# One transformer layer on one core: small jobs moved to odd gaps, chunks of later batches earlier, tile rows scaled two tiles ahead

## Chip, cores and metric

The kernel runs on one core of one Trainium2 chip. The metric is device time in microseconds from the launch of the program to its end; less is better.

## What is computed

```python
xn = layernorm(x)                       # x: 4 batches, 1024 tokens, 128 features, f32
q, k, v = (lowrank(xn per head, U, V, b) for q, k, v)       # 8 heads of 16
attn = softmax(q @ k.T / 4) @ v         # per batch and head, 1024 x 1024 scores
z = layernorm(xn) * ln_w + ln_b
e = argmax(z @ router_w); s = sigmoid(max(z @ router_w))    # one of 8 experts
routed = (silu((z*s) @ gate_w[e]) * ((z*s) @ up_w[e])) @ down_w[e]
shared = (silu(z @ sh_gate) * (z @ sh_up)) @ sh_down        # 128 -> 256 -> 128
out = x + attn + xn + routed + shared
```

## The kernel before

**Attention sets the beat.** Tokens are cut into 8 chunks of 512 (two a batch) and heads into 8 groups of four (two a batch). For each group and half of its queries (a *half*, 16 in all) every score is computed twice: first as a 128x512 block whose row maxima VectorE takes (`block_of_scores` on TensorE, `row_max` on VectorE, 512 blocks in all), then transposed, with the negated maxima as three more rows of the contraction, so that ScalarE can take the exponential of two banks at once (`scores`, `exp`), and then times the values (`values`). One loop over *gaps* n from -48 to 512 writes all this out by hand on each engine. Gap n has block n+48; from gap 0 on, four gaps make one unit v: in its gaps 0 and 1 TensorE computes `scores` of unit v+1, in gaps 2 and 3 `values` of unit v. ScalarE issues an exponential at the start of every even gap. Blocks use two PSUM banks in turn, so block m waits until the maximum of block m-2 is taken (`a_max`).

**Everything else is a job.** All other work for TensorE stands in one PSUM bank, number 7, one job at a time: a job is written by TensorE at the end of gap n (`write_job`), which first waits until the job before it has been read (`misc_read`). ScalarE reads it in its own gap n, behind an exponential if n is even; VectorE reads it in its gap n+1, behind a row maximum. The kinds: `x` (transpose a normalised chunk), `q`, `k`, `v` (project it), `nm` (transpose the negated maxima of a half; ScalarE copies them to `NMT`, and the SP queue sends them with three DMAs into `QS`, on which the next half's `scores` wait through `nm_in`), `out` (transpose an attention output; VectorE divides), `gate`, `up`, `down` (shared expert, by chunk), and `tile` and `gu`, one pair for each of 39 tiles of 128 routed tokens: `tile` k computes the down projection of tile k-1 and transposes the scaled rows `XE` of tile k, `gu` k multiplies these by the expert's gate and up weights; ScalarE takes a tanh and VectorE two products.

**A planner at the top of the program** places the jobs (`NEED`, `fits`, `place`). `NEED[kind]` is how many gaps a job keeps to itself; `place` takes the first free gap from the one asked for. TILE0 is 86, and tiles follow each other 8.6 gaps apart.

**GpSimd** walks the same gaps. It splits the negated maxima in three parts (`finalize`), scatters the rows to their tiles by 32 indirect DMAs (`SCATTER_AT`), scales the rows of a tile (`scale_rows`, three instructions, then `xe_done`), normalises a chunk (`normalize`), adds its residual and bias (`residual`), and forms the remainders of q and k in three bfloat16 parts (`split_chunk`, `split_low`). **The SP queue** also walks the gaps and issues nearly all DMAs in that order: the rows of a tile (`load_rows`), its weights, the parts of a chunk (`store_parts`), their way back (`load_piece`), the negated maxima. An issue that must wait for a semaphore holds everything behind it.

Of the kernel before, what the change touches and what calls it, by code (L numbers as in the profile page):

```python
# [5 lines left out]
def build_kernel(nc, x, UqT, Vq, bq, UkT, Vk, bk, UvT, Vv, bv, ln_w, ln_b, router_w,  # L6
# [36 lines left out]

    NEED = {"tile": 2, "gu": 3, "gate": 3, "up": 2, "down": 2, "out": 2, "rank": 2, "q": 2, "k": 2, "x": 1, "v": 1, "z": 2, "nm": 1}
    taken, AT = {}, {}

    def fits(n, kind):
# [1 line left out]
                and all(NEED[taken[n - d][0]] <= d for d in range(1, 4) if n - d in taken))  # L51

    def place(n, kind, k):
        while not fits(n, kind):
            n += 1
        taken[n], AT[kind, k] = (kind, k), n
        return n
# [12 lines left out]
    for k in range(NS + 1):  # L70
        n = place(TILE0 + int(k * TILE_STEP), "tile", k)
        if k < NS:
            place(n + 3, "gu", k)
    for b, n in zip(range(1, B), (4, 100, 220)):
        for c in (G * b, G * b + 1):
            n = place(n, "x", c)
            n = place(max(n + 2, AT["k", c - 1] + 15 if c % 2 else 0), "q", c)
            n = place(n + 2, "k", c) + 10
        for c in (G * b, G * b + 1):
            place(4 * NU // B * (b - 1) + 3 if b > 1 else AT["k", c] + 2, "v", c)  # L80
# [8 lines left out]
    LOW_AT = {AT["k", c] + 6: c for c in range(2, NCH)}  # L89
    PARTS_AT = {AT["k", c] + 11: c for c in range(2, NCH)}  # L90
    XN_AT = {AT["x", c] - 8: c for c in range(2, NCH)}
    PIECE_AT = {}
    for g in range(2, NGRP):
        first = max(AT["k", g // G * 2 + 1] + 18 + 24 * (g % G), 4 * UPG * (g - 2) + 2)
# [18 lines left out]
    with ctx:  # L113
# [153 lines left out]
        def _(sp):  # L267
# [34 lines left out]
            def load_rows(k):  # L302
                sp.dma_start(XS[:, k % 2, :], slot_x[ds(k * P, P), :]).then_inc(xs_in[k % 2], 16)
# [13 lines left out]
            for n in range(-LEAD, NGAP + 1):  # L317
                kind, k = job(n - 2)
                if kind == "nm":
                    sp.wait_ge(misc_read, IX["nm", k] + 1)  # L320
                    b, g, qh = half_of(k)
                    for a in range(NPART):
                        sp.dma_start(QS[KR + a:KR + a + 1, k // 2 % NBUF, :, qh * CH:(qh + 1) * CH],
                                     NMT[a * HG:(a + 1) * HG, :]).then_inc(nm_in, 16)
                if kind == "gu" and k + 2 < NS:
                    sp.wait_ge(xe_done, k + 1)
                    load_rows(k + 2)
                    sp.wait_ge(misc_ps, IX["gu", k] + 1)
                    load_gate_up(k + 2)
                if kind == "tile" and k >= 1:  # L330
                    sp.wait_ge(misc_read, IX["tile", k] + 1)
                    sp.dma_start(slot_y[(k - 1) * P:k * P, :], YS[:, k % 2, :]).then_inc(ys_out[k % 2], 16)
                    if k + 1 < NS:
                        load_down(k + 1)
                if n == WEIGHTS:
                    sp.wait_ge(tile_expert, 1)
                    for k in range(2):
                        load_gate_up(k)
                        load_down(k)
                if n == AT["tile", 0] - 8:  # L340
                    sp.wait_ge(scat_out, 16 * NT)
                    load_rows(0)
                    load_rows(1)
                if n in PARTS_AT:
                    c = PARTS_AT[n]
                    sp.wait_ge(parts_done, c - 1)
                    for k in range(2):
                        store_parts(c, k, parts_out)
                if n in PIECE_AT:
                    g, piece = PIECE_AT[n]  # L350
                    if piece == 0:
                        sp.wait_ge(parts_out, 32 * 2 * (g // G))
                        if g >= NBUF:
                            sp.wait_ge(s_ps, 2 * UPG * (g - NBUF + 1))
                    load_piece(sp, g, piece)
# [11 lines left out]
        def _(pool):  # L367
# [111 lines left out]
            for n in range(-LEAD, NGAP + 3):  # L479
                done, first = divmod(n + LEAD, BPH)  # L480
                if first == 0 and 1 <= done <= NHALF_G:
                    finalize(done - 1)
                kind, k = job(n - 2)
                if kind == "out":
                    add_output(k)
                if n == AT["tile", 0] - 3:
                    pool.wait_ge(w_in, 16 * N_W)
                    scale_rows(0)
                if kind == "gu" and k + 1 < NS:
                    scale_rows(k + 1)  # L490
                if n in (-12, -8):
                    residual((n + 12) // 4)
                if n in XN_AT:
                    c = XN_AT[n]
                    if c >= 4:
                        pool.wait_ge(misc_ps, IX["x", c - 2] + 1)
                    else:
                        pool.wait_ge(xnT_ps, c - 1)
                    normalize(c, lambda j: XN[:, c % 2, j, :]).then_inc(xn_done, 1)
                    residual(c)  # L500
                if kind == "k":
                    split_chunk(k)
                if n - 2 in LOW_AT:
                    split_low(LOW_AT[n - 2])
                if n in SCATTER_AT:
                    t = SCATTER_AT[n]
                    if t == 0:
                        pool.wait_ge(place_done, 1)
                        pool.wait_ge(score_done, 1)
                        pool.wait_ge(zero_out, 32)  # L510
                    pool.indirect_dma_start(out=slot_x[:, :], out_offset=bass.IndirectOffsetOnAxis(ap=DSTI[:, t:t + 1], axis=0),  # L511
                                            in_=ZALL[:, t, :], in_offset=None).then_inc(scat_out, 16)
                if n in GATHER_AT:
                    t = GATHER_AT[n]
                    if n == GATHER:
                        for s in range(2):
                            pool.wait_ge(ys_out[s], 16 * ((NS + s) // 2))
                        pool.wait_ge(scat_out, 16 * NT)
                    pool.indirect_dma_start(out=ZALL[:, t, 0:D], out_offset=None, in_=slot_y[:, :],  # L519
                                            in_offset=bass.IndirectOffsetOnAxis(ap=DSTI[:, t:t + 1], axis=0)).then_inc(yg_in[t // TB], 16)  # L520
                if n in ADD_AT:
                    b = ADD_AT[n]
                    t = slice(b * TB, (b + 1) * TB)
                    pool.wait_ge(yg_in[b], 16 * TB)
                    pool.wait_ge(misc_read, IX["down", 2 * b + 1] + 1)
                    pool.wait_ge(o_done, min(4 * (b + 1), OUTS_BEFORE_ADD))
                    nc.gpsimd.tensor_tensor(RES[:, t, :], RES[:, t, :], ZALL[:, t, 0:D], ALU.add).then_inc(routed_add, 1)
# [564 lines left out]
```

## Time and profile before

| | us |
|---|---|
| time, median of 3 (lowest, highest) | 602.87 (601.43, 603.61) |
| profiled execution: its time | 603.23 |
| its span, first to last instruction | 601.5 |
| first block of scores; gap 0; last block | 39.3; 82.5; 563.6 |

VectorE runs one row maximum a gap, so the starts of line L732 date the gaps: the maximum of block n+48 belongs to gap n (gap 0 at 82.5 us, gap 80 at 170.1, gap 120 at 210.3, gap 400 at 496.9). Between gap 0 and the last block a gap takes 1.04 us in the mean ((563.6 - 82.5) / 463). A gap without a job takes 0.65 us. A matmul's end is modelled and its record overlaps the next, so starts say more than lengths. Granted clock 1.00 in the profile is 2.4 GHz and 0.50 is 1.2 GHz.

### The profile page before, as it was taken

To read this page: it belongs to the slowest core of one execution; us is meant where nothing else is said; L and a number is where in the kernel's file an instruction comes from. 1 tells how busy PE (TensorE), PEld (TensorE's weight loads), DVE (VectorE), ACT (ScalarE), POOL (GpSimd) and SP (SyncE) were. 2 spreads that over 40 slices of the span, in tenths; PEclk is the share of its full clock that TensorE was granted. 3 is DMA by queue.
4 is the path that set the end of the run, shared out by engine and by line. 5 is a ranking of instruction groups with operands and counts; after the bars stand their busy time and mean duration, and the time that the engine had idled before them with its cause. 6 is when DMAs were issued, how large, how long until landed. Compare 5 with 4: busy or idle time off the path is not lost.

```text
span 601.5 us, 23281 instructions
## 1 busy us (share of the span) xinstructions
PE 542.4 (90%) x10092; PEld 296.5 (49%) x10092; DVE 426.9 (71%) x812; ACT 361.7 (60%) x526; POOL 248.2 (41%) x381
## 2 busy tenths in 40 slices
PE   7749999899989979999999999999999999999994
PEld 2315534445455545555555555655655555555341
DVE  4856688877788656687788776787788787777600
ACT  1482146745466755775667667756565666555683
POOL 5380283376574442422262462331212212154862
PEclk8859899999999989999999999999999999999998
DMA  6476000261432132233542241443432221011151
GB/s 149 137 243 153 2 3 2 72 187 55 130 87 65 49 107 71 59 116 117 144 128 70 59 124 52 135 127 106 121 99 78 58 58 46 16 35 28 33 147 45
DMA packets 62522, 52.80 MB, mean 88 GB/s; under 512 B 9107, under 2 KB 54483, under 8 KB 62419
## 3 DMA queue, kind: packets, MB, share of 16 engines
q1 hardware_dynamic: 57107, 46.01, 26.8%
q0 software_dynamic: 2048, 4.21, 2.3%
q10 hardware_dynamic: 3264, 1.09, 1.1%
q8 instruction: 79, 1.29, 0.9%
q14 instruction: 24, 0.20, 0.1%
HBM read 35.38 MB, written 15.63 MB: 85 GB/s over the span
## 4 chain that ended last, share of the span: by engine, by line
PE 65%; DVE 13%; issue 8%; ACT 5%; DMA 4%; POOL 3%; ACTq 2%; POOLq 0%
PE PS L888 50%; PE PS L1040 11%; DVE MXP L732 6%; ACT U L604 2%; PE PS L1012 1%; DVE HID L847 1%; DMA KS<-split_scr 1%; DMA LNR<-in_ln_b_dram 1%; PE PS L955 1%; DVE U L863 1%; DVE U L838 1%; ACT NMT L642 1%; PE PS L973 1%; DVE U L837 1%; DMA split_scr<-U 1%
## 5 line engine op out<-in xcount | busy, mean ns | idle before, releaser
L732 DVE TENSOR_REDUCE MXP<-PS 128x1 f32<-128x512 f32 x512 | 338.4, 688 | 127.7 <-PE PS L888 126.2
L604 ACT ACTIVATE U<-PS 128x1024 f32<-128x1024 f32 x256 | 257.9, 1024 | 111.8 <-PE PS L888 111.3
L888 PE MATMUL PS<-KS,QS 96*32 96x512 bf16 x2240 | 218.3, 391 | 21.0 <-DMA KS<-split_scr 11.4
L888 PE MATMUL PS<-QS,KS 99*32 99x512 bf16 x2048 | 158.0, 380 | 1.4 <-ACT U L604 1.3
L1040 PE MATMUL PS<-U,VST 128*32 128x256 f32 x2048 | 156.2, 381 | 0.6 <-ACT U L604 0.6
L888 PEld LDWEIGHTS PS<-KS,QS 96*32 96x32 bf16 x2240 | 60.1, 96 | 106.3 <-DVE MXP L732 69.4
L1040 PEld LDWEIGHTS PS<-U,VST 128*32 128x32 f32 x2048 | 66.5, 111 | 43.3 <-issue 6.5
L888 PEld LDWEIGHTS PS<-QS,KS 99*32 99x32 bf16 x2048 | 59.0, 97 | 43.8 <-ACT U L604 6.5
L420 POOL CAST NMP<-NMF 128x16 bf16<-128x16 f32 x48 | 9.8, 204 | 120.3 <-DVE NMF L739 118.1
L457 POOL TENSOR_TENSOR RES<-RES,U 128x256 f32<-128x256 f32 x16 | 11.7, 731 | 114.3 <-DVE U L863 114.3
L888 PE MATMUL PS<-U,WGU 128*32 128x128 f32 x1248 | 41.5, 273 | 4.8 <-ACT NMT L642 3.2
L888 PEld LDWEIGHTS PS<-U,WGU 128*32 128x32 f32 x1248 | 34.5, 110 | 15.7 <-ACT NMT L642 5.6
L888 PE MATMUL PS<-XFT,SHGU 128*32 128x512 f32 x256 | 33.9, 599 | 2.6 <-DVE HID L847 1.2
L519 POOL DMA_INDIRECT ZALL<-slot_y,DSTI x32 | 30.7, 959 | 10.9 <-issue 10.1
L511 POOL DMA_INDIRECT slot_x<-ZALL,DSTI x32 | 31.1, 971 | 9.0 <-issue 9.0
L638 ACT ACTIVATE U<-PS 128x256 f32<-128x256 f32 x39 | 14.9, 382 | 25.4 <-PE PS L888 25.4
L441 POOL TENSOR_TENSOR U<-U,LNR 128x128 f32<-128x128 f32 x39 | 17.7, 454 | 29.6 <-DMA U<-slot_x 29.6
L888 PE MATMUL PS<-WD,U 128*32 128x128 f32 x624 | 24.6, 276 | 4.3 <-DVE U L863 2.0
L443 POOL TENSOR_SCALAR U<-U 128x128 f32<-128x128 f32 x39 | 23.5, 602 | 3.9
L888 PEld LDWEIGHTS PS<-WD,U 128*32 128x32 f32 x624 | 16.0, 109 | 17.2 <-DVE U L863 4.9
L631 ACT ACTIVATE U<-PS 128x128 f32<-128x128 f32 x39 | 10.8, 278 | 20.8 <-PE PS L888 20.6
L428 POOL TENSOR_TENSOR QF<-QF,PARTS 128x1024 f32<-128x1024 f32 x6 | 12.8, 2135 | 25.3 <-ACT PARTS L621 25.3
(132 smaller groups left out, 511.3 us busy)
## 6 DMA issues: line engine op xcount, KB each, us to landing
QS<-split_scr SPq DMA_DIRECT2D x48, 128.0 KB, 3.6
split_scr<-PARTS SPq DMA_DIRECT2D x14, 384.0 KB, 3.1
KS<-split_scr SPq DMA_DIRECT2D x42, 128.0 KB, 3.1
WGU<-in_gate_w_dram SPq DMA_DIRECT2D x39, 128.0 KB, 2.1
WGU<-in_up_w_dram SPq DMA_DIRECT2D x39, 128.0 KB, 2.1
WD<-in_down_w_dram SPq DMA_DIRECT2D x39, 128.0 KB, 2.3
U<-slot_x SPq DMA_DIRECT2D x39, 64.5 KB, 2.4
slot_y<-U SPq DMA_DIRECT2D x39, 64.0 KB, 1.5
```

Of the source, the lines that this page charges most:

```text
L428: nc.gpsimd.tensor_tensor(QF0[:, :, :], QF0[:, :, :], PARTS0[:, :, 0, :], ALU.subtract).then_inc(crest_done, 1)
L441: o.done(nc.gpsimd.tensor_tensor(XE[:, k % 2, :], rows, LNR[:, 0, :], ALU.mult))
L443: nc.gpsimd.tensor_scalar(XE[:, k % 2, :], XE[:, k % 2, :], score, None, ALU.mult).then_inc(xe_done, 1)
L457: nc.gpsimd.tensor_tensor(dst, dst, OTM[:, :, :, :].rearrange("p t h d -> p t (h d)"), ALU.add).then_inc(o_done, 1)
L511: pool.indirect_dma_start(out=slot_x[:, :], out_offset=bass.IndirectOffsetOnAxis(ap=DSTI[:, t:t + 1], axis=0), in_=ZALL[:, t, :], in_offse ...
L519: pool.indirect_dma_start(out=ZALL[:, t, 0:D], out_offset=None, in_=slot_y[:, :], in_offset=bass.IndirectOffsetOnAxis(ap=DSTI[:, t:t + 1], ...
L604: nc.scalar.activation(PR[:, (v % 2) * 2 + hp], PS[:, 2 * hp:2 * hp + 2, :], ACT.Exp, scale=SCALE).then_inc(p_done, 1)
L631: last = nc.scalar.activation(XET[:, :], PS[:, 7, D:D + P], ACT.Copy)
L638: nc.scalar.activation(THR[:, :], PS[:, 7, 0:I], ACT.Tanh, scale=0.5).then_inc(tile_th, 1)
L732: nc.vector.tensor_reduce(MXP[:, i % 2, j // 2, j % 2:j % 2 + 1], PS[:, 4 + j % 2, :], AX.X, ALU.max).then_inc(a_max, 1)
L888: last = mm(dst[cols], lhsT[:, cols], rhs, **flags)
L1040: last = mm(PS[j * VM:(j + 1) * VM, 6, q], VST[:, b % 2, g, kt, j, :], PR[:, (v % 2) * 2 + j // 2, j % 2, q], start=(kt == 0 and part == 0 ...
```

## The change

The planner gets a rule: the kinds that ScalarE reads first (`tile`, `gu`, `q`, `k`, `x`, `v`, `nm`) may stand from gap 0 on in odd gaps only. `x`, `v` and `nm` keep two gaps to themselves instead of one, and `gu` is asked for two gaps behind its `tile` instead of three. The chunks of batches 2 and 3 are asked for from gaps 66 and 190 on instead of 100 and 220. The residual of a chunk no longer follows its normalising at once; it stands nine gaps behind its `k`. GpSimd scales the rows of tile k+2 at its gap of tile k (those of tiles 0 and 1 five gaps ahead of tile 0); before, it scaled those of tile k+1 at the gap of gu k. The SP queue loads the rows of tile k+3 at gu k, and those of tile 2 two gaps ahead of tile 0.

```diff
-    NEED = {"tile": 2, "gu": 3, "gate": 3, "up": 2, "down": 2, "out": 2, "rank": 2, "q": 2, "k": 2, "x": 1, "v": 1, "z": 2, "nm": 1}
+    NEED = {"tile": 2, "gu": 3, "gate": 3, "up": 2, "down": 2, "out": 2, "rank": 2, "q": 2, "k": 2, "x": 2, "v": 2, "z": 2, "nm": 2}
+
+    ODD = ("tile", "gu", "q", "k", "x", "v", "nm")
...
-        while not fits(n, kind):
+        while not fits(n, kind) or n % 2 == 0 and n >= 0 and kind in ODD:
...
-            place(n + 3, "gu", k)
-    for b, n in zip(range(1, B), (4, 100, 220)):
+            place(n + 2, "gu", k)
+    for b, n in zip(range(1, B), (4, 66, 190)):
...
+    RES_AT = {AT["k", c] + 9: c for c in range(2, NCH)}
...
-                if kind == "gu" and k + 2 < NS:
-                    sp.wait_ge(xe_done, k + 1)
-                    load_rows(k + 2)
-                    sp.wait_ge(misc_ps, IX["gu", k] + 1)
-                    load_gate_up(k + 2)
+                if kind == "gu":
+                    if k + 3 < NS:
+                        sp.wait_ge(xe_done, k + 2)
+                        load_rows(k + 3)
+                    if k + 2 < NS:
+                        sp.wait_ge(misc_ps, IX["gu", k] + 1)
+                        load_gate_up(k + 2)
...
+                if n == AT["tile", 0] - 2:
+                    sp.wait_ge(xe_done, 1)
+                    load_rows(2)
...
-                if n == AT["tile", 0] - 3:
+                if n == AT["tile", 0] - 5:
                     pool.wait_ge(w_in, 16 * N_W)
                     scale_rows(0)
-                if kind == "gu" and k + 1 < NS:
-                    scale_rows(k + 1)
+                    scale_rows(1)
+                if kind == "tile" and k + 2 < NS:
+                    scale_rows(k + 2)
...
-                    residual(c)
+                if n in RES_AT:
+                    residual(RES_AT[n])
```

Three places show what that does to the order. The first is TensorE around job nm 5 (`PS<-IDB,NMP`) and gu 7 (`PS<-U,WGU`); `PS<-KS,QS` is a block, and `PS<-QS,KS` or `PS<-U,VST` the rest of a gap. Before:

```order
L888 MATMUL PS<-QS,KS 32x512 x8
L1007 MATMUL PS<-IDB,NMP 12x128 x4
L888 MATMUL PS<-KS,QS 32x512 x4
L888 MATMUL PS<-QS,KS 32x512 x8
L888 MATMUL PS<-U,WGU 32x128 x16
L888 MATMUL PS<-KS,QS 32x512 x4
L1040 MATMUL PS<-U,VST 32x256 x4
```

After:

```order
L898 MATMUL PS<-QS,KS 32x512 x8
L1017 MATMUL PS<-IDB,NMP 12x128 x4
L898 MATMUL PS<-KS,QS 32x512 x4
L1050 MATMUL PS<-U,VST 32x256 x4
L898 MATMUL PS<-KS,QS 32x512 x4
L1050 MATMUL PS<-U,VST 32x256 x4
L898 MATMUL PS<-U,WGU 32x128 x16
L898 MATMUL PS<-KS,QS 32x512 x4
```

The two jobs stood one gap apart (gaps 148 and 149) and now stand two apart (149 and 151).

The second is GpSimd between the split of chunk 4 (`QF<-QF,PARTS`) and the rows that tile 4 needs (the next `U<-U,LNR` triple). Before:

```order
L428 TENSOR_TENSOR QF<-QF,PARTS 128x1024
L400 TENSOR_SCALAR XN<-RES,MV,RSTD 128x128 x4
L408 TENSOR_TENSOR RES<-RES,XN 128x512
L409 TENSOR_TENSOR RES<-RES,BVR 128x512
L441 TENSOR_TENSOR U<-U,LNR 128x128
L442 TENSOR_TENSOR U<-U,LNR 128x128
L443 TENSOR_SCALAR U<-U 128x128
```

After, from the rows scaled for tile 1 on:

```order
L449 TENSOR_TENSOR U<-U,LNR 128x128
L450 TENSOR_TENSOR U<-U,LNR 128x128
L451 TENSOR_SCALAR U<-U 128x128
L440 TENSOR_TENSOR PARTS<-QF,PARTS 128x2x512
L416 TENSOR_TENSOR RES<-RES,XN 128x512
L417 TENSOR_TENSOR RES<-RES,BVR 128x512
L408 TENSOR_SCALAR XN<-RES,MV,RSTD 128x128 x4
L449 TENSOR_TENSOR U<-U,LNR 128x128
```

Chunk 5 is still normalised (`XN<-`) near chunk 4's split, but the residual in front of it is chunk 4's, the rows of tiles 0 and 1 are scaled ahead of both, and the triple behind it is for tile 2.

The third is the SP queue ahead of tile 0: the rows (`U<-slot_x`) and the negated maxima of nm 3 (`QS<-NMT`). Before:

```order
L303 DMA U<-slot_x 128x129 x2
L264 DMA QS<-split_scr 16x4x1024
L264 DMA KS<-split_scr 16x4x1024
L264 DMA QS<-split_scr 16x4x1024
L264 DMA KS<-split_scr 16x4x1024
L323 DMA QS<-NMT 1x4x512 x3
L264 DMA QS<-split_scr 16x4x1024
```

After:

```order
L306 DMA U<-slot_x 128x129 x2
L267 DMA KS<-split_scr 16x4x1024
L267 DMA QS<-split_scr 16x4x1024
L267 DMA KS<-split_scr 16x4x1024
L306 DMA U<-slot_x 128x129
L267 DMA QS<-split_scr 16x4x1024
L281 DMA split_scr<-PARTS 128x3x512 x2
L326 DMA QS<-NMT 1x4x512 x3
```

The negated maxima now stand behind the rows of tile 2 (which wait for `xe_done`) and behind the parts of chunk 4 (which wait for `parts_done`).

The new table as a whole, counted from the planner. Of 118 jobs of the seven kinds at gap 0 and later, 66 stood in even gaps, now none. Ten jobs stood one gap behind an nm, now none. Of the 39 gu, 28 had the next job three gaps behind them and 6 four; now 11 and 27. Of the 14 out jobs ahead of gap 460, 12 had the next job two gaps behind; now 1, and 12 have it three behind.

## Rows read from the trace of the kernel before

**Rows 1.** The page, part 1: busy time, share of the span and instructions by engine.

```profile
PE 542.4 (90%) x10092; PEld 296.5 (49%) x10092; DVE 426.9 (71%) x812; ACT 361.7 (60%) x526; POOL 248.2 (41%) x381
```

**Rows 2.** The page, part 5: line, tile, shape, count | busy, mean ns | idle, releaser.

```profile
L732 DVE TENSOR_REDUCE MXP<-PS 128x1 f32<-128x512 f32 x512 | 338.4, 688 | 127.7 <-PE PS L888 126.2
```

**Rows 3.** VectorE in order of time: start, length, line, count [idle before <-releaser].

```profile
163.66 7.10 DVE L732 TENSOR_REDUCE MXP<-PS 128x1 f32<-128x512 f32 x11
...
184.16 1.99 DVE L732 TENSOR_REDUCE MXP<-PS 128x1 f32<-128x512 f32 x3 [0.62 <-PE PS L888]
```

**Rows 4.** VectorE, the two gate/up jobs of tiles 7 and 8.

```profile
247.41 0.69 DVE L732 TENSOR_REDUCE MXP<-PS 128x1 f32<-128x512 f32 x1 [1.75 <-PE PS L888]
...
255.34 0.69 DVE L732 TENSOR_REDUCE MXP<-PS 128x1 f32<-128x512 f32 x1 [0.84 <-PE PS L888]
```

**Rows 5.** VectorE, gate/up job of tile 9 and tile 10 three gaps behind it.

```profile
268.84 0.42 DVE L838 SCALAR_TENSOR_TENSOR U<-U,PS 128x256 f32<-128x256 f32 x1
269.18 3.26 DVE L732 TENSOR_REDUCE MXP<-PS 128x1 f32<-128x512 f32 x5
```

**Rows 6.** TensorE, tile 13 two gaps behind job out 5.

```profile
295.49 0.64 PE L888 MATMUL PS<-WD,U 128*32 128x128 f32 x16 [0.34 <-DVE U L863]
```

**Rows 7.** ScalarE around job nm 5.

```profile
244.52 1.02 ACT L604 ACTIVATE U<-PS 128x1024 f32<-128x1024 f32 x1 [0.46 <-PE PS L888]
245.44 0.57 ACT L642 ACTIVATE NMT<-PS 12x512 bf16<-12x512 bf16 x1
```

**Rows 8.** VectorE, tile 37, one gap behind nm 13 (the last of four).

```profile
503.60 2.00 DVE L732 TENSOR_REDUCE MXP<-PS 128x1 f32<-128x512 f32 x3 [1.05 <-PE PS L888]
```

**Rows 9.** Who waited for whom on TensorE: total us, times, longest.

```profile
PE PS L888 <- ACT NMT L642: 5.6, 10, 0.7
...
PE PS L888 <- ACT U L604: 1.3, 4, 0.6
```

**Rows 10.** The same for the weight loads.

```profile
PEld PS L888 <- ACT NMT L642: 11.1, 11, 1.2
```

**Rows 11.** GpSimd between 204 and 215 us.

```profile
204.73 2.13 POOL L428 TENSOR_TENSOR QF<-QF,PARTS 128x1024 f32<-128x1024 f32 x1 [1.10 <-ACT PARTS L621]
206.86 3.12 POOL L400 TENSOR_SCALAR XN<-RES,MV,RSTD 128x128 f32<-128x128 f32 x4
210.06 1.26 POOL L408 TENSOR_TENSOR RES<-RES,XN 128x512 f32<-128x512 f32 x1
...
213.71 0.60 POOL L443 TENSOR_SCALAR U<-U 128x128 f32<-128x128 f32 x1
214.28 2.13 POOL L432 TENSOR_TENSOR PARTS<-QF,PARTS 128x1024 bf16<-128x1024 f32 x1
```

**Rows 12.** TensorE, the same stretch.

```profile
214.37 0.43 PE L888 MATMUL PS<-IDF,U 128*32 128x128 f32 x8 [3.88 <-POOL U L443]
```

**Rows 13.** The same stretch: us, engines busy, then the granted clock, DMA share, GB/s.

```profile
212.00:214.40 2.40, 0.03 (x4) 0.03 (x5) 0.00 (x0) 0.00 (x0) 2.22 (x5) 1.00 0.21 58
214.40:216.00 1.60, 1.60 (x24) 0.84 (x28) 0.69 (x1) 0.54 (x3) 1.60 (x1) 0.65 0.00 0
216.00:218.00 2.00, 2.00 (x24) 1.00 (x20) 1.08 (x2) 0.93 (x1) 1.82 (x4) 0.50 0.56 179
```

**Rows 14.** All engines around tile 0.

```profile
174.25 0.46 POOL L441 TENSOR_TENSOR U<-U,LNR 128x128 f32<-128x128 f32 x1 [1.95 <-DMA U<-slot_x]
...
176.10 0.43 PE L888 MATMUL PS<-IDF,U 128*32 128x128 f32 x8 [1.51 <-POOL U L443]
```

**Rows 15.** The SP queue around tile 0.

```profile
172.25 0.82 SPq L303 DMA_DIRECT2D U<-slot_x  x2
...
175.64 1.93 SPq L323 DMA_DIRECT2D QS<-NMT  x3
```

**Rows 16.** The page, part 5, as in Rows 2: a cast of the negated maxima.

```profile
L420 POOL CAST NMP<-NMF 128x16 bf16<-128x16 f32 x48 | 9.8, 204 | 120.3 <-DVE NMF L739 118.1
```

**Rows 17.** The page, part 6: issues, KB each, us to landing.

```profile
slot_y<-U SPq DMA_DIRECT2D x39, 64.0 KB, 1.5
```

## The prediction

> **What bounds the kernel now.** I read the page first, then the waits, then the engines in order of time. TensorE counts as busy for 542.4 of 601.5 us; VectorE 426.9, ScalarE 361.7, GpSimd 248.2 [rows 1]. VectorE's 512 row maxima date the gaps [rows 2]. Where no job stands, eleven of them follow each other in 7.10 us without a pause, 0.65 us a gap [rows 3]: both engines run at their rate there, and ScalarE and GpSimd have room. So 463 gaps would take 301 us from gap 0 to the last block; they take 481. The other 180 us are jobs, and the question of every part of the change is which jobs get cheaper, by their place alone, since no arithmetic is added or removed.
>
> What a job costs by its place, read from pauses of VectorE ahead of a maximum. A tile alone costs the 0.62 us for which TensorE keeps VectorE without a block [rows 3]. A gu alone costs 0.84 us of that kind [rows 4], and then two products of 0.4 us each ahead of the next maximum [rows 5], less what VectorE catches up: 1.5 us between neighbours, though TensorE's own part is some 0.87. That second part means that TensorE waits for a maximum four gaps behind the gu. Work of TensorE that stands three gaps behind falls into that wait: tile 10 behind gu 9 starts at 269.3 and five maxima run through in 3.26 us as if it were not there [rows 5]. I call this cover; it is worth up to 0.65 us. Two gaps behind is too early: the bank is not read yet, and tile 13 behind out 5 waits 0.34 us for VectorE's read and is then paid in full [rows 6].
>
> **Part 1: nothing stands one gap behind an nm.** There the second job waits until ScalarE has copied NMT, and that copy stands behind an exponential of 1.02 us, because nm stood in an even gap [rows 7]. Gu 7, behind nm 5, shows a pause of 1.75 us where gu 8 has 0.84 [rows 4]. The five gu of this kind (3, 7, 18, 29, 33) pause 1.86, 1.75, 1.49, 1.53 and 1.75: 4.2 us over 0.84 each, first and last like the row of gu 7. The four tiles (11, 22, 26, 37) pause 1.26 (22), 1.53 (26) and twice 1.05 [rows 8], 2.4 us over 0.62 each. One up behind nm 15 adds the 0.7 that is the longest such wait [rows 9]. Sum -7.3 us. Bounds: TensorE's idle time put down to this copy, 5.6 us in ten waits [rows 9], and the weight loads', 11.1 in eleven [rows 10]; I take the value between, because it is read at the engine that sets the beat. All ten pairs are gone.
>
> **Part 2: the stall at tile 4.** GpSimd does chunk 4's split for 2.13 us, then normalises chunk 5 for 3.12, adds its residual (1.26, and the bias as much again), and only then scales the rows of tile 4 [rows 11]. TensorE is idle for 3.88 us until that scaling ends [rows 12]. Behind the idle stretch the granted clock is 0.65 and then 0.50, that is the lower of its two levels, for some 3.6 us, where it was 1.00 before [rows 13]; 1.6 us at 0.65 and 2.0 at 0.50 lose 1.6 us of work. Together 5.5; less what the tile would cost anyway in the same places, the maxima around it give 5.2. After the change rows are scaled some 17 gaps, or 15 us, ahead of their tile, and GpSimd's longest row of work is about 10 us (normalise 3.1, residual 2.5, split 2.1, low part 2.1), so this goes whole: -5.2 us, bounds 3.9 and 5.5.
>
> **Part 3: tile 0.** TensorE waits 1.51 us at tile 0 for its first scaling, which waited for the rows [rows 14]. Two gaps more and one later tile take that away: -1.4 us, bounds 0 and 1.5.
>
> **Part 4: a new wait at the SP queue.** Nm 3's DMAs now stand behind the rows of tile 2, which wait for GpSimd to scale tile 0, and behind chunk 4's parts, which wait for `split_low(4)`. Before, they stood behind rows and pieces that were free to go, three issues from 175.64 on [rows 15]. Behind the maximum of gap 80, GpSimd now has the split of the negated maxima (five instructions of 0.2 us, with steps between 1.4 [rows 16]), two triples (from 174.25 to TensorE's start at 176.10 for one [rows 14], 3.4 for two) and the low part 2.13 [rows 11]; SP two stores and three issues of 0.64 [rows 15], 2.6 with the last one's start; landing 1.5, by the nearest small transfer [rows 17]. With 0.9 us for the maximum itself that is 11.9 us. TensorE needs them at gap 92: 12 gaps of 0.65, a tile and a gu, 10.0 us. So TensorE stands for about +1.9 us. Bounds: 0, if SP or the landing is quicker, and 5.5, if it reaches the 3.88 us of tile 4 and with it the 1.6 us of clock [rows 12, 13]. I take +1.8, since each piece has its row.
>
> In the pages, the Trainium skill (DMA: Bandwidth & Descriptors, Anatomy of one DMA) says that a semaphore is waited for on the issuing sequencer before dispatch, never by the DMA engines. By that rule the negated maxima can't pass the stores; if a queue let them pass, this term would be 0 and the sum 1.8 us lower. No row here shows such a case.
>
> **Part 5: cover lost and won.** Odd places make gu-to-next distances even: of 28 gu with a job three gaps behind them 11 stay, the others go to four, where nothing is covered. But an out stands in an even gap, so 12 of 14 now have an odd job three gaps behind instead of two. An out costs VectorE's 0.25 and 0.42 us ahead of the next maximum, as the gate/up job its products, so I count it as cover too; no job stands three behind an out now, so the trace shows it only by that likeness. 28 covers become 23: 5 x 0.65 = +3.2 us. Bounds: 0 (small jobs gain little from cover, and two-gap waits as in [rows 6] go), and +11 (17 x 0.65, if an out covers nothing).
>
> **Part 6: reads that no longer stand behind an exponential.** 66 jobs move from even to odd gaps. TensorE's idle time behind an exponential is 1.3 us in four waits [rows 9]; gu 8 stands in an odd gap and costs what the gu in even gaps without an nm cost, 1.5 us. So ScalarE's order is hidden already, by the next block: -0.8 us, bounds -1.3 and 0. What moves the other way: an exponential in the next even gap now starts behind the job's read. Its result is needed three gaps on, 2 us, and a read takes 0.6 at most [rows 7]: nothing. Batches 2 and 3 moved earlier only shift the same jobs: nothing, apart from part 2.
>
> **The sum.** -7.3 - 5.2 - 1.4 + 1.8 + 3.2 - 0.8 = -9.7 us. The profiled execution's own time is 603.23 (span 601.5): 593.5. It stands 0.36 above the median 602.87, so the median after should be 593.1.
>
> **Rivals.**
> - *An out covers nothing.* Then part 5 is +11 instead of +3.2: 601. For: no row shows it. Against: VectorE's reads are of the same kind, and tile 13 at distance two waits for just them [rows 6].
> - *The new wait is long.* Scatter, scaling, low part, stores and maxima are one chain through two engines; 2 us more, and the pause is long enough for the clock as in [rows 12, 13]: +3.7, so 597. The 1.51 us at tile 0 left the clock at 1.00.
> - *The clock falls behind even a short pause.* Here a pause of 3.88 us brought the lower level, one of 1.51 did not; if one of 1.9 us at gap 92 does, add the 1.6 us of [rows 13]: 594.7. The Trainium skill (TensorE: Matmul & The Clock Gate, What's actually happening) says the default is throttled and sustained activity releases it, which speaks for this; the trace agrees in the long pause.
> - *The stall does not go but moves.* Chunk 5's split, normalising and residual may delay another scaling by as much as now: part 2 is 0, 598.3. Against: 15 us of lead.
> - *Slower.* Every exponential behind an odd job waits for it: if its delay reached `values` two gaps later, each of the 66 moved jobs would cost the 0.28 us read or more. The mechanism is ScalarE's order, the place every unit from gap 86 on. It decides once a read plus TensorE's job (0.6 to 1.5 us) exceeds the 2 us of slack; at 0.3 us x 66 = 20 us less 9.7 it gives 613. Against: the gu in odd gaps (22 of 39 before) cost no more than the even ones.
>
> **How the numbers follow.** Forecast near 593.1 (590 to 596): 0.62. Long wait, 597: 0.10. Clock behind a short pause, 594.7: 0.06. Stall moves, 598.3: 0.06. Out covers nothing, 601: 0.09. Slower, 613: 0.05. Other sums of the bounds on the low side, near 588: 0.02. The range 589 to 598.5 takes in the forecast, the clock, the long wait and the moved stall, 0.84. A measurement of this kernel can tell 0.5% from no change, 3 us. Faster: 0.62 + 0.10 + 0.06 + 0.06 + 0.02 and a little of the out case, 0.88; within 3 us 0.07; slower 0.05.
>
> **What would show it.** Right: TensorE's wait for ScalarE's NMT copy near zero; no wait for GpSimd's scaling over 1 us, granted clock 1.00 near tile 4; one wait of about 2 us for the NMT transfer at gap 92, with the SP queue's stores right ahead of it; the job behind an out without a pause of its own on VectorE; the gu behind nm 5 with 0.84 us instead of 1.75. Wrong: more idle time at VectorE's maxima four gaps behind the gu than 17 x 0.65 us, exponentials that TensorE waits for, or a second dip of the clock.

## The result, and the profile after

| | before | after |
|---|---|---|
| median (lowest, highest), us | 602.45 (601.43, 603.61) | 597.98 (596.33, 600.47) |
| ratio of the times, 95% interval | | 0.993 (0.991 to 0.995) |
| profiled execution: time; span | 603.23; 601.5 | 596.83; 595.1 |
| gap 0; gap 0 to 460; gap 460 to the end | 82.5; 477.8; 41.2 | 80.8; 474.0; 40.4 |

Forecast was a gain of 9.7 us; the medians show 4.5. The time lies inside the range, and less than half of the gain came. One execution each of the fifth to the eighth experiments' kernels ran over 1.5% longer at a lower clock; the ratios below leave these out, the medians do not, and the eighth's rows are read from the twelfth, which has the same table of gaps. The last line of the table is read from the starts of the row maxima, which date the gaps; of the prelude's 1.7 us most is the half clock that the execution before had at 71.5 us and this one had not.

The page of the kernel after, parts 1 and 5, answers to [rows 1, 2] (line 732 is now 742):

```profile
PE 541.8 (91%) x10092; PEld 301.4 (51%) x10092; DVE 427.0 (72%) x812; ACT 361.9 (61%) x526; POOL 249.1 (42%) x381
...
L742 DVE TENSOR_REDUCE MXP<-PS 128x1 f32<-128x512 f32 x512 | 337.2, 686 | 122.8 <-PE PS L898 119.6
```

Busy times are the same within 1 us, as they should be where only places change. VectorE's idle time ahead of a maximum went from 127.7 to 122.8 us, and from gap 0 on this execution is 4.6 us shorter: nearly the whole effect is that.

**The parts that came as forecast.** VectorE in order of time around gu 7 and gu 8, kernel after; it answers to [rows 4]:

```profile
247.45 0.69 DVE L742 TENSOR_REDUCE MXP<-PS 128x1 f32<-128x512 f32 x1 [0.83 <-PE PS L898]
248.06 0.41 DVE L847 SCALAR_TENSOR_TENSOR U<-U,PS 128x256 f32<-128x256 f32 x1
...
253.52 0.69 DVE L742 TENSOR_REDUCE MXP<-PS 128x1 f32<-128x512 f32 x1 [0.84 <-PE PS L898]
```

Gu 7, which paused VectorE for 1.75 us behind nm 5, now pauses it for 0.83, like gu 8. TensorE's row of waits for ScalarE's NMT copy, 5.6 us in ten before [rows 9], is gone. So is the 3.88 us stall at tile 4 [rows 12], and tile 0 costs 0.22 us where it cost 1.92.

**The new wait at gap 92.** TensorE in order of time, kernel after:

```profile
183.74 0.49 PE L898 MATMUL PS<-KS,QS 96*32 96x512 bf16 x4
186.35 0.61 PE L898 MATMUL PS<-QS,KS 99*32 99x512 bf16 x8 [2.12 <-DMA QS<-NMT]
186.79 0.39 PE L898 MATMUL PS<-KS,QS 96*32 96x512 bf16 x4
187.01 0.61 PE L898 MATMUL PS<-QS,KS 99*32 99x512 bf16 x8
188.12 0.91 PE L904 MATMUL PS<-IDF,XN 128*128 128x128 f32 x4 [0.50 <-POOL XN L408]
```

The SP queue and GpSimd at the same time:

```profile
182.31 0.91 SPq L281 DMA_DIRECT2D split_scr<-PARTS  x2
183.26 1.93 SPq L326 DMA_DIRECT2D QS<-NMT  x3
```

```profile
180.13 2.15 POOL L440 TENSOR_TENSOR PARTS<-QF,PARTS 128x1024 bf16<-128x1024 f32 x1
182.24 1.28 POOL L416 TENSOR_TENSOR RES<-RES,XN 128x512 f32<-128x512 f32 x1
183.60 1.26 POOL L417 TENSOR_TENSOR RES<-RES,BVR 128x512 f32<-128x512 f32 x1
184.85 3.12 POOL L408 TENSOR_SCALAR XN<-RES,MV,RSTD 128x128 f32<-128x128 f32 x4
```

The wait that was forecast at 1.9 us is there with 2.12: the low part of chunk 4 ends at 182.3, only then SP stores the parts, and the negated maxima follow. What the forecast had not seen is the last row of TensorE. A second chain ends almost at the same place: GpSimd adds chunk 4's residual (2.5 us) and only then normalises chunk 5, whose transpose stands at gap 93. That chain ends at 188.0, 1.6 us behind the first, so without the first wait TensorE would stand for the second.

The windows of the kernel after (us, engines busy, then granted clock, DMA share, GB/s):

```profile
104.00:106.40 2.40, 1.48 (x24) 0.53 (x24) 2.40 (x4) 0.34 (x1) 2.14 (x2) 1.00 0.09 26
106.40:109.80 3.40, 3.40 (x32) 1.57 (x32) 3.31 (x8) 1.26 (x2) 0.00 (x0) 0.50 0.63 222
...
184.00:186.40 2.40, 0.28 (x9) 0.05 (x8) 1.62 (x4) 0.10 (x1) 2.40 (x3) 1.00 0.62 216
186.40:188.30 1.90, 1.40 (x22) 0.60 (x23) 0.69 (x1) 1.02 (x1) 1.90 (x4) 1.00 0.62 164
188.30:191.70 3.40, 3.40 (x32) 1.56 (x34) 1.38 (x2) 1.51 (x2) 1.16 (x3) 0.50 0.29 87
```

Behind the wait the clock is at its lower level for 3.4 us, 1.7 us of work lost. Before, a pause of 1.51 us had left it alone and one of 3.88 had not; here 2.12 us, with a further 0.50 soon behind, brought it. That is no fixed price: a pause of 2.18 us in the first experiment's profiled execution did not.

**VectorE's ranking steps.** The first of the two windows has another cause. VectorE, kernel after, and GpSimd beside it:

```profile
96.08 1.98 DVE L800 TENSOR_TENSOR PREF<-CNT,T 128x256 f32<-128x256 f32 x1
...
101.63 1.98 DVE L813 SCALAR_TENSOR_TENSOR BASE<-NTE,CNT 128x8 f32<-128x8 f32 x1
103.53 0.68 DVE L742 TENSOR_REDUCE MXP<-PS 128x1 f32<-128x512 f32 x1
104.13 0.96 DVE L816 TENSOR_TENSOR INC<-INC,TOT 128x256 f32<-128x256 f32 x1
105.02 0.68 DVE L742 TENSOR_REDUCE MXP<-PS 128x1 f32<-128x512 f32 x1
105.62 0.89 DVE L819 TENSOR_TENSOR INC<-INC,BASE 128x256 f32<-128x256 f32 x1
```

```profile
95.64 2.14 POOL L436 TENSOR_TENSOR QF<-QF,PARTS 128x1024 f32<-128x1024 f32 x1 [12.83 <-ACT PARTS L631]
...
101.45 2.13 POOL L440 TENSOR_TENSOR PARTS<-QF,PARTS 128x1024 bf16<-128x1024 f32 x1 [1.27 <-ACT PARTS L658]
103.54 1.27 POOL L416 TENSOR_TENSOR RES<-RES,XN 128x512 f32<-128x512 f32 x1
104.89 1.33 POOL L417 TENSOR_TENSOR RES<-RES,BVR 128x512 f32<-128x512 f32 x1
```

An operation on 8 numbers a partition takes 1.98 us and ends with GpSimd's; before, the same step took 0.15:

```profile
103.71 2.12 DVE L796 TENSOR_TENSOR_SCAN ENDT<-NTE,ZER 128x8 f32<-128x8 f32 x1
...
107.11 0.15 DVE L803 SCALAR_TENSOR_TENSOR BASE<-NTE,CNT 128x8 f32<-128x8 f32 x1
107.78 0.41 DVE L806 TENSOR_TENSOR INC<-INC,TOT 128x256 f32<-128x256 f32 x1
108.71 0.41 DVE L809 TENSOR_TENSOR INC<-INC,BASE 128x256 f32<-128x256 f32 x1
```

Those are VectorE's rows of the kernel before; there only the scan (2.12, after 0.16) and one earlier step (1.17, after 0.41) were held. In all, the 27 ranking steps went from 12.2 to 13.9 us, and TensorE waits for a maximum beside them for up to 1.46 us (1.21 before). That fits the Trainium skill (SBUF — State Buffer, Who interferes with whom): a VectorE instruction with two SBUF inputs contends with a GpSimd instruction that reads SBUF, and whichever has the port keeps it for its whole length. Behind TensorE's wait the clock falls in all five profiled executions in which it is 1.45 us or more (kernel after, first, second, third and seventh experiments), and in three of the nine in which it is 1.2 to 1.3 us.

### The profile page after: what moved, and what is told of

It is laid out like the page before. It is cut to its first block, busy times and chain, and to the rows that moved or that the text cites. A ratio compares the mean times of both kernels' runs of the same rounds, so it can differ in the third digit from the quotient of the medians.

```text
span 595.1 us, 23281 instructions
## 1 busy us (share of the span) xinstructions
PE 541.8 (91%) x10092; PEld 301.4 (51%) x10092; DVE 427.0 (72%) x812; ACT 361.9 (61%) x526; POOL 249.1 (42%) x381
## 4 chain that ended last, share of the span: by engine, by line
PE 68%; DVE 16%; issue 5%; DMA 3%; ACT 3%; POOL 2%; ACTq 2%; POOLq 0%; DVEq 0%
PE PS L898 51%; PE PS L1050 12%; DVE MXP L742 9%; DVE U L848 2%; PE PS L1022 2%; DVE U L847 2%; DVE HID L857 1%; DMA LNR<-in_ln_b_dram 1%; ACT U L614 1%; DMA KS<-split_scr 1%; PE PS L965 1%; PE PS L983 1%; ACT PARTS L631 1%; PE PS L904 1%; DVE RES L865 1%
## 5 line engine op out<-in xcount | busy, mean ns | idle before, releaser
L742 DVE TENSOR_REDUCE MXP<-PS 128x1 f32<-128x512 f32 x512 | 337.2, 686 | 122.8 <-PE PS L898 119.6
L898 PE MATMUL PS<-KS,QS 96*32 96x512 bf16 x2240 | 221.3, 390 | 27.6 <-DVE MXP L742 17.8
L1050 PE MATMUL PS<-U,VST 128*32 128x256 f32 x2048 | 158.0, 381 | 0.6 <-ACT U L614 0.6
L1050 PEld LDWEIGHTS PS<-U,VST 128*32 128x32 f32 x2048 | 68.6, 111 | 41.6 <-issue 6.1
L898 PEld LDWEIGHTS PS<-U,WGU 128*32 128x32 f32 x1248 | 36.0, 109 | 7.0 <-DVE U L873 0.3
L436 POOL TENSOR_TENSOR QF<-QF,PARTS 128x1024 f32<-128x1024 f32 x6 | 12.9, 2144 | 31.6 <-ACT PARTS L631 31.6
L898 PEld LDWEIGHTS PS<-WD,U 128*32 128x32 f32 x624 | 17.9, 110 | 10.2 <-ACT PARTS L631 2.3
```

Of the source, the lines that this page charges most:

```text
L436: nc.gpsimd.tensor_tensor(QF0[:, :, :], QF0[:, :, :], PARTS0[:, :, 0, :], ALU.subtract).then_inc(crest_done, 1)
L742: nc.vector.tensor_reduce(MXP[:, i % 2, j // 2, j % 2:j % 2 + 1], PS[:, 4 + j % 2, :], AX.X, ALU.max).then_inc(a_max, 1)
L898: last = mm(dst[cols], lhsT[:, cols], rhs, **flags)
L1050: last = mm(PS[j * VM:(j + 1) * VM, 6, q], VST[:, b % 2, g, kt, j, :], PR[:, (v % 2) * 2 + j // 2, j % 2, q], start=(kt == 0 and part == 0 ...
```

## Experiments

All twelve were timed with the kernel before beside them; "before" there had medians of 602.17 (first four), 601.96 (next four) and 601.63 us (last four), so differences to it are the ones to read. Intervals of the ratio are 0.2 to 0.4% to each side, 1 to 2.5 us.

**First and second: one chain each.** At gap 92 two chains end, SP's and GpSimd's. The first experiment moves SP's two blocking issues behind the negated maxima:

```diff
-    PARTS_AT = {AT["k", c] + 11: c for c in range(2, NCH)}
+    PARTS_AT = {AT["k", c] + (14 if c == 4 else 11): c for c in range(2, NCH)}
...
-                if n == AT["tile", 0] - 2:
+                if n == AT["tile", 0] + 1:
```

> The changed kernel with one thing moved on the SP queue: the parts of chunk 4 are stored three gaps later and the rows of tile 2 loaded three gaps later, so that the three DMAs of nm 3 go ahead of both. Theory A, two causes in series: TensorE's 2.1 us wait at gap 92 goes from the NMT transfer, but the next job there, x 5, then waits as long for GpSimd's normalising of chunk 5, so the time stays within 1 us of the 598.0 us of the changed kernel and the clock still falls there. Theory B, the SP queue alone is the cause: the wait goes, 2.1 us and the half clock behind it with it, 594.5 us.

The second takes the residual out of the way of the normalising:

```diff
-    RES_AT = {AT["k", c] + 9: c for c in range(2, NCH)}
+    RES_AT = {AT["k", c] + (20 if c == 4 else 9): c for c in range(2, NCH)}
```

> The changed kernel with the residual of chunk 4 eleven gaps later, behind the normalising of chunk 5, the SP queue as changed. Theory A, two causes in series: x 5 no longer waits for GpSimd, the wait for the NMT transfer stays at about 2 us: 0.6 us to 1.2 us less than the changed kernel, 597 us. Theory B, the SP queue alone: nothing changes, 598.0 us.

Measured: 598.88 us, ratio 0.9928, and 597.64, ratio 0.9904. Neither is better than the kernel after (0.993) by more than its interval. TensorE's longest wait behind gap 90, in the first and in the second:

```profile
187.34 0.63 PE L904 MATMUL PS<-IDF,XN 128*128 128x128 f32 x4 [2.18 <-POOL XN L408]
```

```profile
189.64 0.61 PE L898 MATMUL PS<-QS,KS 99*32 99x512 bf16 x8 [2.12 <-DMA QS<-NMT]
```

Take one chain away and TensorE waits as long for the other. Behind the second's wait the clock falls, as in the kernel after. In the first's profiled execution it stays at 1.00 there, against theory A, and that execution takes 594.43 us; the other six take 597.5 to 599.3 at a lower mean clock (0.968 to 0.977 against 0.979).

**Third: both.** Both edits together.

> The changed kernel with both edits: nm 3's DMAs ahead of chunk 4's parts and tile 2's rows, and chunk 4's residual behind chunk 5's normalising. Theory A: TensorE waits at gap 92 for neither, granted clock 1.00 there in every phase, 2 us for the wait and up to 2 us for the clock: 595 us. Theory B: the same as the SP edit alone, whatever that gives.

Measured: 591.52 us (590.98 to 594.31), ratio 0.9819 (0.979 to 0.985): 10.7 us under before, so 6.2 better than the kernel after with its 4.5. The windows over the place:

```profile
183.00:187.00 4.00, 3.55 (x58) 1.97 (x53) 3.24 (x6) 2.33 (x4) 3.82 (x7) 1.00 0.84 269
187.00:191.00 4.00, 4.00 (x104) 2.75 (x104) 2.69 (x4) 3.36 (x6) 3.84 (x5) 1.00 0.40 117
```

No pause over 0.5 us and a full clock. So the place at gap 92 was worth 6.2 us by the medians. By the two profiled executions, 596.83 and 593.39, it is 3.4 (2.12 and 0.50 of waiting and 1.7 of clock, less 0.9 that the kernel after makes up elsewhere). The rest is in executions of the kernel after without a profile: its eight times run from 596.3 to 600.5, and the four above 598 have mean clocks of 0.967 to 0.971, the four below 0.973 to 0.977. So some executions lose the clock more often; where, I can't show. How much of the 6.2 us is clock can be estimated: an execution's span times its mean granted clock is about what it would take at full clock. The medians of that are 578.8 us for the kernel after and 575.7 for the third experiment, 3.1 us apart. The rest of the 6.2 us is more time at the lower clock, at this place or at others.

**Fourth: part 2 alone.** The kernel before with scaling two tiles ahead, rows loaded a tile earlier and the residual moved, planner untouched.

```diff
+    RES_AT = {AT["k", c] + 9: c for c in range(2, NCH)}
...
-                if kind == "gu" and k + 1 < NS:
-                    scale_rows(k + 1)
+                if kind == "tile" and k + 2 < NS:
+                    scale_rows(k + 2)
```

> The kernel before with one part of the change alone: rows scaled two tiles ahead (GpSimd and the SP queue's loads) and the residual nine gaps behind its k; the table of gaps as before. Theory: the 3.88 us stall at tile 4 goes and the 1.6 us of half clock behind it, with tile 0 as before: 597 us, and the granted clock 1.00 between 210 and 225 us. Rival, the stall only moves to another tile: 601 to 602 us.

Measured: 597.19 us, ratio 0.9909 (0.988 to 0.994), 5.0 us less; part 2's term was 5.2. The stall is gone, not moved: behind tile 0 TensorE waits nowhere for over 1 us, and the clock stays at 1.00 from gap 0 to the last block. At tile 0 it still waits 1.45 us, though GpSimd may scale its rows two gaps earlier.

**Fifth: part 1 alone.** The kernel before with nothing but

```diff
-"nm": 1}
+"nm": 2}
...
-        while not fits(n, kind):
+        while not fits(n, kind) or n % 2 == 0 and n >= 0 and kind == "nm":
```

> The kernel before with one part of the change alone: a transpose of neighbour lists keeps two gaps to the job ahead of it and stands in odd gaps only. No scaling ahead, no moved residual, no load moved, later batches' chunks where they were. Theory A (Part 1 of the prediction is worth its price, and what went missing in the kernel after was lost elsewhere, in the gaps before 64 and at gap 92): the pauses behind such transposes go, 7.3 us of the 602.4, so about 595, and no half clock around 188. Theory B (Part 1 was priced too high, most of its pauses lay beside work that would have waited anyway): half of that or less, 598.5 or more. The stall at tile 4 (5.35 us and 1.99 us there) stays in both.

Measured: 594.03 us, ratio 0.9856 (0.984 to 0.988), 7.9 us less; part 1's term was 7.3. Theory A. But the stall at tile 4 does not stay as it was: in this trace TensorE waits for a scaling twice, 2.40 us at 226.8 and 1.89 us at 340.1, with 3.4 us at the lower clock behind each, where before it was 3.88 us with 3.4 once. TensorE's waits for the NMT copy are gone; the weight loads' 11.1 us [rows 10] are now

```profile
PEld PS L888 <- ACT NMT L642: 0.3, 1, 0.3
```

**Sixth and eleventh: the parity rule.** The kernel after without the rule, and with the rule turned to even gaps:

```diff
-        while not fits(n, kind) or n % 2 == 0 and n >= 0 and kind in ODD:
+        while not fits(n, kind):
```

> The kernel after without its parity rule: jobs that ScalarE reads first may stand in any gap; the larger distances, the chunks moved forward, the scaling ahead and the moved residual stay. Theory A (the parity carries a gain of its own, as jobs in even gaps have their read queued behind an exponential): transposes of neighbour lists and tile groups in even gaps cost a pause again, of 0.3 to 0.9 us each in some ten places, so 600 to 602, against 598.0 with the rule. Theory B (the larger distances alone take the pauses away and the parity adds nothing): 598 or a little less, since fewer jobs are pushed back by a gap.

```diff
-        while not fits(n, kind) or n % 2 == 0 and n >= 0 and kind in ODD:
+        while not fits(n, kind) or n % 2 == 1 and n >= 0 and kind in ODD:
```

> The kernel after with its parity rule turned round: the jobs that ScalarE reads first stand in even gaps only, those in which an exponential begins. All else as in the kernel after. Theory A (the place against the exponential matters): each of some 90 jobs has its read queued behind an exponential of 1.02 us; the neighbour lists and tiles of the kernel before in even gaps paid 0.3 to 0.9 us for that where the next job came soon, so 10 to 20 us slower than after, 608 to 618. Theory B (with the larger distances every read has time enough and parity is worth nothing, as the sixth experiment's 597.6 against 598.0 says): 597 to 600.

Measured: 597.56 us without the rule, ratio 0.9915 (0.990 to 0.993), the same as with it. With even gaps 611.23, ratio 1.0148 (1.011 to 1.019), 13 us slower than after. The time is what theory A named; its mechanism is not what the trace shows. Gaps 300 to 460 take 161.4 us there and 161.5 in the kernel after, with 56 and 58 jobs (two `v`, 0.87 us each, stand elsewhere): a read behind an exponential costs at most some 1.7 us in 160 gaps. TensorE's waits for an exponential are 1.6 us in five, after 1.7 in five. The 13 us lie ahead of gap 300, in waits for VectorE and GpSimd at places that moved by a gap. TensorE, eleventh experiment, three of them:

```profile
132.06 1.94 PE L898 MATMUL PS<-XFT,SHGU 128*32 128x512 f32 x8 [2.98 <-DVE RES L865]
...
182.44 0.27 PE L1017 MATMUL PS<-IDB,NMP 128*12 128x128 bf16 x2 [1.36 <-POOL NMP L428]
...
219.78 0.27 PE L1017 MATMUL PS<-IDB,NMP 128*12 128x128 bf16 x2 [1.79 <-POOL NMP L428]
```

and half clock behind each, 3.4, 6.8 (with a second wait of 1.21 us inside it) and 3.4 us:

```profile
132.00:135.40 3.40, 3.34 (x25) 1.08 (x29) 1.54 (x4) 0.68 (x2) 2.49 (x4) 0.51 0.70 175
...
183.10:189.90 6.80, 5.59 (x68) 3.25 (x61) 2.77 (x4) 2.09 (x4) 6.36 (x9) 0.50 0.72 220
...
220.60:224.00 3.40, 3.40 (x56) 2.81 (x51) 1.23 (x2) 1.28 (x3) 0.61 (x1) 0.51 0.04 11
```

An nm one gap earlier meets GpSimd's split of the maxima unfinished, with work of chunk 4 in front of that split. The even gap alone does not bring it: the kernel before has these nm in the same gaps, 84 and 116, its chunk 4 later, and no such wait. The sixth has the same kinds of wait (2.02, 1.36 and 2.07 us).

**Seventh: the port.** The third experiment's kernel with chunk 2's residual out of the ranking steps:

```diff
-    RES_AT = {AT["k", c] + (20 if c == 4 else 9): c for c in range(2, NCH)}
+    RES_AT = {AT["k", c] + (20 if c in (2, 4) else 9): c for c in range(2, NCH)}
```

> The third experiment's kernel with one more number: the residual of chunk 2, a two-input addition of GpSimd, comes 20 gaps behind k instead of 9, and so no longer over VectorE's ranking steps of the second batch. Theory A (a small VectorE operation that begins while GpSimd adds two tiles of SBUF waits until that ends): the two increments of the ranking take 0.41 us again as in the kernel before, instead of 0.96 and 0.89, the waits for the maxima near 104 us become shorter by about 1 us, and the time is 590.5. Theory B (the steps were stretched by something else, a DMA or their own operands): they still take 0.9 us, time 591.5 as in the third experiment. With another kind of GpSimd work taking the place, the other two stretched steps (1.98 us each) stay, since the chunk's split still stands over them.

Measured: 592.91 us, ratio 0.9837 (0.982 to 0.986). The rows:

```profile
103.88 1.98 DVE L813 SCALAR_TENSOR_TENSOR BASE<-NTE,CNT 128x8 f32<-128x8 f32 x1
105.78 0.68 DVE L742 TENSOR_REDUCE MXP<-PS 128x1 f32<-128x512 f32 x1
106.38 0.41 DVE L816 TENSOR_TENSOR INC<-INC,TOT 128x256 f32<-128x256 f32 x1
106.71 0.68 DVE L742 TENSOR_REDUCE MXP<-PS 128x1 f32<-128x512 f32 x1
107.31 0.41 DVE L819 TENSOR_TENSOR INC<-INC,BASE 128x256 f32<-128x256 f32 x1
```

The two steps beside the residual are 0.41 us again, and the one beside the low part, which did not move, is still 1.98. So GpSimd's addition holds them. TensorE's wait of 1.45 us, which stands beside the 1.98 us step, stays, and so does the half clock behind it (106.6 to 110.0 us). The gain of 1 us does not show: the time is not shorter than the third's 591.52, whose ratio of 0.9819 lies at the lower edge of this interval.

**Ninth: parts 1 and 2 together.** The fifth and fourth experiments' edits in one kernel; tiles, chunks and everything else as before.

> The eighth experiment's kernel with the job behind an output transpose at two gaps again instead of three: neighbour lists in odd gaps with two gaps ahead, scaling two tiles ahead and the moved residual, nothing else of the change. Theory A (the gains of the fifth and the fourth experiment, 7.9 and 5.0 us, add up): 602.0 - 12.9 = 589.1, and the third gap behind 13 output transposes is worth the rest of the eighth's gain, 6 to 7 us. Theory B (Parts 1 and 2 help each other and the third gap is worth little): 585 or less.

Measured: 589.57 us, ratio 0.9787 (0.975 to 0.983), 12.1 us less; 12.9 by addition. Within the intervals the two parts don't overlap.

**Eighth: three gaps behind an out.** The ninth's kernel with one number more:

```diff
-"out": 2,
+"out": 3,
```

> A version of its own on the table of the kernel before: transposes of neighbour lists in odd gaps with two gaps ahead of them, scaling two tiles ahead and the moved residual as in the change, the job behind an output transpose three gaps behind it instead of two; tiles, tile groups and later batches' chunks without parity rule and at their old dates. Theory A (the gain lies in Parts 1 and 2, and moving the chunks forward costs what it brings): the gains of the fifth and fourth experiments add up, 602.4 - 7.3 - 5.2 = 590, and some us less for 13 jobs behind output transposes that pause less (at most 13 x 0.65 = 8.5 us): 582 to 590. Theory B (Parts 1 and 2 overlap, since the same pauses are counted in both): 594 or more.

Measured: 582.54 us, ratio 0.9669 (0.965 to 0.969): 19.4 us under before, 7.4 under the ninth by the differences. At full clock, estimated as in the third, the two are 4 us apart; the rest is clock. What the third gap does is read on TensorE at tile 9. With two gaps (ninth):

```profile
256.12 0.64 PE L896 MATMUL PS<-WD,U 128*32 128x128 f32 x16 [0.34 <-DVE U L871]
```

With three the wait is gone, and by the starts of the row maxima six of the seven tiles three behind an out cost 0.13 to 0.14 us each (one nothing), where five of the six two behind cost 0.61. That is the cover of part 5. It does not come free: six shared-expert jobs no longer fit ahead of gap 460, and from there to the end it takes 48.0 us (twelfth experiment) instead of 40.8 (ninth).

**Tenth: chunks forward.** The eighth's kernel with the change's dates:

```diff
-    for b, n in zip(range(1, B), (4, 100, 220)):
+    for b, n in zip(range(1, B), (4, 66, 190)):
```

> The eighth experiment's kernel with the change's earlier dates for the later batches' chunks (starts at gaps 66 and 190 instead of 100 and 220), without the parity rule of tiles and tile groups. Theory A (moving the chunks forward is what cost the kernel after its missing gain, since their transfers and splits then meet the neighbour lists' waits and the tiles' first gaps): 3 to 8 us slower than the eighth, 586 to 591. Theory B (the dates alone are free, and it needs the parity rule's shifts of the first 64 gaps and at gap 93 to cost something): 582.5 within 1 us.

Measured: 583.87 us, ratio 0.9695 (0.966 to 0.974), 1.7 us worse than the eighth by the differences, which the two intervals together can't tell from nothing. Theory B nearly; the dates bring back two waits of tile 0 and nm 3, here without a half clock behind them:

```profile
180.12 0.43 PE L896 MATMUL PS<-IDF,U 128*32 128x128 f32 x8 [2.07 <-POOL U L449]
185.74 0.61 PE L896 MATMUL PS<-QS,KS 99*32 99x512 bf16 x8 [1.49 <-DMA QS<-NMT]
```

**Twelfth: the best version.** The eighth's kernel, with chunk 2's residual 20 gaps behind its k.

> The eighth experiment's kernel with chunk 2's residual 20 gaps behind k instead of 9. In the eighth it stands where VectorE ranks the second batch. Theory A (a GpSimd addition of two SBUF tiles holds a small VectorE step that begins beside it, and the end follows): the stretched ranking steps become 0.41 us or less again and the time is 0.5 to 1 us shorter, 581.5 to 582. Theory B (it holds the steps, but TensorE has work meanwhile): the rows shorten and the time stays at 582.5.

Measured: 580.38 us (579.37 to 582.11), ratio 0.9638 (0.960 to 0.967), 21.3 us under before and some 17 under the change. The 27 ranking steps take 11.5 us, and VectorE's row of maxima reads

```profile
L740 DVE TENSOR_REDUCE MXP<-PS 128x1 f32<-128x512 f32 x512 | 337.5, 687 | 106.4 <-PE PS L896 105.2
```

16.4 us less idle time ahead of a maximum than in the kernel after. Whether the last 1.8 us are the port is open: the difference to the eighth is about the width of the intervals.

## Why the prediction was wrong, point by point

- **Part 1** (-7.3): right. Alone it gives 7.9 us, and all ten pauses are gone. That is not the price of the pauses alone, as two waits for a scaling took more there than the one before; at full clock (the estimate of the third experiment) it is 9.1, still between the bounds of 5.6 and 11.1.
- **Part 2** (-5.2): right, 5.0 alone. It adds to part 1, 12.1 for both.
- **Part 3** (-1.4): right in size, 1.92 to 0.22 us at tile 0. Of its two reasons the earlier scaling is not enough by itself: with it and the old table the fourth experiment still waits 1.45 us. That leaves tile 0's later place, which no run tests alone.
- **Part 4** (+1.8): this is the step that failed, by its size. The wait itself was right in place, chain and length, 2.12 against 1.9. But the sum took it as the whole price, and the two edits that remove the place are worth 6.2 us together, of which some 3.1 are waiting and the rest clock (3.4 us between the two profiled executions). Two things were missing: a second chain (residual, then normalising) 1.6 us behind the first, which makes TensorE wait again and keeps either repair alone from helping, and the half clock behind (3.4 us at 0.50 in the profiled execution, 1.7 us of work), which I had as a rival at 0.06 and as part of a bound that I thought needed 3.88 us of idling. The rivals *long wait* and *clock behind a short pause* were each half of it.
- **Part 5** (+3.2) and **part 6** (-0.8): together with part 3, what remains of the change once gap 92 is repaired. The third experiment stands 10.7 us under before; the forecast without part 4 was 11.5. That an out covers is shown, 0.13 us for a tile three behind it, so the rival *an out covers nothing* is out. It covers less than the 0.65 of the sum, 0.48, while a tile four behind a gu costs 0.65 where one three behind cost 0.01; with these rows, read on tiles alone, 17 covers lost and 12 won would be 17 x 0.64 - 12 x 0.48 = +5.1 us, an estimate 1.9 above part 5's term. The time does not show these 1.9, as they are within the intervals. That ScalarE's order is nearly free is shown too, by gaps 300 to 460 of the eleventh experiment. The rule that gives the change its name is worth nothing measurable in sum (sixth experiment: 0.4 us, within the intervals; without it more gu but fewer outs have their next job three gaps behind), and its opposite loses its 13 us mostly elsewhere.
- **"Batches 2 and 3 moved earlier only shift the same jobs: nothing."** Wrong in kind, small in size. A moved job takes its GpSimd operations with it. Those of chunks 4 and 5 landed beside tile 0; by the tenth experiment that costs at most some 1.7 us where nothing else is in the way. The ranking steps (1.6 us more on VectorE) met chunk 2, which is not of these batches: the rule moved its k from gap 8 to 13 (in the sixth experiment, without the rule, it stays at 8), and with it its split, low part and residual.

By the medians the account closes: parts 1 and 2 give 12.1 us and the kernel after 4.5, so 7.6 went back. Gap 92 took 6.2 of it; the rest, 1.4, stands against 1.0 in the forecast (parts 3, 5 and 6), well within the intervals. Against the forecast the miss is 5.2 us, of which part 4 is 4.4.

## What to carry over

Where a new wait is forecast, look for the next chain that ends within a microsecond or two behind it, and price the place as the later of the two plus the lower clock that a pause can bring; a repair must then take both away. When jobs move, list what each brings to every engine, and see whose small operations it will stand over. And test the parts alone: here two plain parts were worth 12.1 us, one number for the gap behind an out another 7, and the rule around which the change was built nothing that could be measured.

## What the runs showed of the hardware

- TensorE's clock fell to its lower level for 3.4 us behind 2.12 us without work, with 0.50 more soon behind (kernel after), and in the eleventh experiment behind waits of 2.98 and 1.79 us for 3.4 us each and of 1.36 with 1.21 us for 6.8; it stayed at 1.00 behind 2.18 us in the first and behind two of 2.07 and 1.49 us, 5.6 us apart, in the tenth. Shorter waits, beside the ranking, brought it in five of five profiled executions at 1.45 us and in three of nine at 1.2 to 1.3. The Trainium skill (TensorE: Matmul & The Clock Gate, What's actually happening) has the throttled state as the default that activity releases; nothing here contradicts that. A pause of 2 us sometimes brings it back and sometimes not, and the times of one kernel spread over 4 us.
- A VectorE step on 8 numbers a partition took 1.98 us beside a two-input operation of GpSimd of 2.13 us and 0.15 without it, ending with it; beside the 1.3 us additions, steps of 0.41 us took 0.96 and 0.89.
